# A factorisation-machine tower on one core: left factors copied to PSUM, and half of the low parts made by GpSimd between the row fetches

## The chip, the cores and the metric

The kernel runs on one core of a Trainium2 chip. A time is the device time of one execution in microseconds (us), on that core. The engines are named as in the profile: PE is TensorE's matmul, PEld its weight load, DVE is VectorE, ACT is ScalarE, POOL is GpSimd, SP is SyncE; SPq and POOLq are the queues' sequencers, on which DMAs are issued.

## The reference, cut to what matters

```
e = stack over f of tbl_f[ids[:, f]]             # 1024 x 39 x 16
x0 = xk = e
for (W, b) in ((w0, b0), (w1, b1), (w2, b2)):    # three interaction layers
    z  = relu(einsum('bhd,bkd,hks->bsd', x0, xk, W) + b)     # s = 128
    layers 1 and 2: xk = first 64 rows of z, the other 64 go to the output
    layer 3:        all 128 rows go to the output
logit = sum over d of the 64 + 64 + 128 output rows          # 1024 x 256
h = relu([logit, dense_ctx] @ W_top1 + b_top1)
h = relu(h @ W_top2 + b_top2)
y = h @ W_top3                                   # 1024 x 1
```

The costly part is each layer's sum over pairs (h, k): a product of two rows, element by element over (batch, d), then a contraction of all the products with W.

## The kernel before, in words

**Tiles and steps.** The batch of 1024 is cut into NBT = 8 batch tiles of 128, and each into TPB = 4 tiles of 4 of the 16 dimensions: 32 tiles, each with COLS = 512 columns (4 dimensions by 128 samples). Step (i, j) is the j-th step of batch tile i. In one step the kernel does layer 0 of tile t, layer 1 of tile t - 1 and layer 2 of tile t - 2 (the code counts the layers from 0, and so does this text from here on; the "layers 2 and 3" of the change are layers 1 and 2 here). Four steps make a period. On every engine the first and last batch tile are written out and those between are a loop.

**Groups.** The pairs of a layer are cut in chunks of up to 128 rows, and up to 4 chunks make a group. Layer 0 has 2 groups (4 and 3 chunks), layers 1 and 2 have 5 each, so a step has 12 groups, called here L0g0, L0g1, L1g0 to L1g4, L2g0 to L2g4. DVE makes a group's products in one instruction (`products`, L494): the left factor is one x0 row set, broadcast over the chunks, the right factor another tensor, and the result goes to one of the RING = 4 slots of `prod`, by the group's place in the step modulo 4. For layers 1 and 2 the left factor is `x0_spread[...][:, g, :]` in SBUF, so both inputs are in SBUF.

**Whole and split groups.** PE takes a whole group straight from `prod` with fp32 matmuls (L388, two instructions a chunk). Groups g = 1 and g = 3 of layers 1 and 2 are split: ACT rounds the product to a high part (`hi_part`, L580), DVE makes the low part as prod - hi (`lo_part`, L469), and PE does three short matmuls a chunk: two on the high part (L376, L378), and after a wait on `lo_made` one on the low part (L382). DVE issues the low part of group g behind the product of g + 1 (LO_LAG = 1). A slot of `prod` comes free when PE has used a whole group or when the low part of a split group is made.

**ACT's order.** ACT runs its work in a fixed order (`step`, L635): for each place it does `hi_part` if the group is split; at L1g0 it empties layer 2's result of the step before, at L1g2 it empties layer 0's result, copies a turned x0 tile (`take_x0`, L615) and, in step j = 1 alone, calls `order_rows(i + 1)` (L608): this waits until all 39 fields of batch tile i + 1 have been gathered, copies them three times to `emb`, and only then does ACT go on to the high part of L1g3. At L2g2 it empties layer 1's result. In steps 2 and 3 it also takes the small dense layers of batch tile i - 1.

**POOL.** GpSimd does nothing but fetch rows (`gather`, L330): for each batch tile it waits until `gathered` and `idx` are free (`emb_ready`), loads the 39 ids of 128 samples, and issues 39 indirect DMAs, one a field (L339).

**SP** issues all other DMAs in a fixed order: saving x0, x1 and x2 to DRAM, reading them back rotated (`x_rot`, L273) and spread (`x_spread`, L287 for x0's part and L290 for the other). The next spread for layer 1 waits until the last group of the current layer 1, L1g4, has been made (L309).

**PE** goes in order through layer 0, the turning of an x0 tile (L356), layer 1, layer 2, and in steps 2 and 3 the dense layers of the batch tile before (L398 to L417).

Of the kernel before, what the change touches and what calls it, by code (L numbers as in the profile page):

```python
# [48 lines left out]
SPLIT = (1, 3)  # L49
NSPLIT = len(SPLIT)  # L50
# [5 lines left out]
X0_SAVED = 4  # L56
assert PER_STEP % RING == 0 and NSPLIT % PARTS == 0 and CHK % WIDTH == 0 and NJ % WIDTH == 0

# [22 lines left out]
def number_groups():  # L81

    t = {k: {} for k in ("number", "split", "whole_held", "split_held", "part_held")}
    slots, parts, n = {}, [], 0
    for step in range(TILES + 2):
        for layer, _ in layers_of(step):  # L90
            for g in range(GROUPS[layer]):
                at, slot = (step, layer, g), slot_of(layer, g)
                t["number"][at], t["split"][at] = n, len(parts)
                if slot in slots:
                    kind, number = slots[slot]
                    t[kind][at] = number
                slots[slot] = ("whole_held", n)
                if is_split(layer, g):
                    if len(parts) >= PARTS:
                        t["part_held"][at] = parts[-PARTS]  # L100
                    slots[slot] = ("split_held", len(parts))
                    parts.append(n)
                n += 1
    return t
# [4 lines left out]
GROWTH = {k: TPB * (2 * NSPLIT if k in ("split", "split_held") else PER_STEP) for k in TABLE}  # L109
# [29 lines left out]
def build(nc, tables, ids, ident, w0a, w0b, w1, w2, w1s, w2s, biases, dense_t, wt1, wt1d, wt2, wt3, out):  # L139
    ctx = ExitStack()  # L140
    with ctx:
# [53 lines left out]
        h1_ps = pb("h1_ps", [P, TOP1 // P, BT])  # L195
        h2_ps = pb("h2_ps", [P, TOP2 // P, BT])
        y_ps = pb("y_ps", [1, COLS])
# [25 lines left out]
        group_made = sem("group_made")  # L223
        hi_made = sem("hi_made")
        lo_made = sem("lo_made")
        group_used = sem("group_used")
# [22 lines left out]
        def _(sp):  # L249
# [74 lines left out]
            sp.wait_ge(y_ready, NBT)  # L324
# [3 lines left out]
        @block.gpsimd  # L328
        def _(pool):
            def gather(b):  # L330

                if not known(b) or b > 0:
                    pool.wait_ge(emb_ready, REP0 * b)
                    pool.sem_inc(rows_free, 1)
                pool.dma_start(idx[:], ids[b]).then_inc(idx_landed, 16)  # L335
                pool.wait_ge(idx_landed, 16 * (b + 1))
                pool.sem_inc(ids_there, 1)
                for f in range(FIELDS):
                    pool.indirect_dma_start(gathered[:, f, :], None, tables[f],  # L339
                                            bass.IndirectOffsetOnAxis(idx[:, f:f + 1], 0)  # L340
                                            ).then_inc(rows_gathered, 16)

            gather(0)
            with pool.Fori(1, NBT) as b:
                gather(b)

        @block.tensor
        def _(pe):
# [11 lines left out]
            def interact(i, j, layer):  # L360
# [8 lines left out]
                for g in range(GROUPS[layer]):  # L369
                    if is_split(layer, g):  # L370
                        part = SPLIT.index(g) % PARTS
                        for c in chunks_of(layer, g):
                            k, n = c % WIDTH, SPLIT_CHUNKS.index(c)
                            if k == 0:
                                pe.wait_ge(hi_made, look_up("split", i, j, layer, g) + 1)
                            nc.tensor.matmul(z[layer][:], w_lo[:, layer - 1, n, :], hi[:, part, k, :],  # L376
                                             start=False, stop=False)
                            nc.tensor.matmul(z[layer][:], w_hi[:, layer - 1, n, :], hi[:, part, k, :],  # L378
                                             start=False, stop=False)
                            if k == 0:  # L380
                                pe.wait_ge(lo_made, look_up("split", i, j, layer, g) + 1)
                            mm = nc.tensor.matmul(z[layer][:], w_hi[:, layer - 1, n, :], lo[:, part, k, :],  # L382
                                                  start=False, stop=False)
# [9 lines left out]
            def top1(b):  # L393
                pe.wait_ge(pooled_ready, 2 * (b + 1))

# [67 lines left out]
        def _(dve):  # L463
            def lo_part(i, j, layer, g):

                part = SPLIT.index(g) % PARTS

                dve.wait_ge(hi_made, look_up("split", i, j, layer, g) + 1)
                nc.vector.tensor_tensor(lo[:, part], prod[:, slot_of(layer, g)], hi[:, part],  # L469
                                        ALU.subtract).then_inc(lo_made, 1)  # L470

            def products(i, j, layer):
# [7 lines left out]
                for g in range(GROUPS[layer]):  # L480
# [3 lines left out]
                    if split is not None:  # L484
                        dve.wait_ge(lo_made, split + 1)
                    c0, n = chunks_of(layer, g)[0], len(chunks_of(layer, g))
# [3 lines left out]
                    else:  # L490
                        rows = P
                        left = x0_spread[layer - 1][:, c0 // NJ:c0 // NJ + 1, :]
# [4 lines left out]
                    if is_split(layer, g - LO_LAG):  # L497
# [3 lines left out]
                for g in range(GROUPS[layer] - LO_LAG, GROUPS[layer]):  # L501
                    if is_split(layer, g):
# [67 lines left out]
        def _(act):  # L570
# [10 lines left out]

            def leave(i, j, layer):
# [52 lines left out]
            def step(i, j):  # L635
# [3 lines left out]
                for layer in range(3):  # L639
                    for g in range(GROUPS[layer]):  # L640
                        if is_split(layer, g) and tile_exists(i, j, layer):
# [21 lines left out]

            act.wait_ge(stage_landed, 32)
# [85 lines left out]
```

## Time and profile before

| | |
|---|---|
| median of 2 runs | 1436.35 us (1436.28 to 1436.42) |
| span of the profiled execution, first to last instruction | 1433.8 us |
| busy in the span: PE, DVE, POOL, ACT | 1298.1, 1194.8, 512.3, 418.6 us |
| mean granted TensorE clock in the span | 0.982 |
| one period of four steps in the steady part | 161.0 us |

The profiled execution's own time is known by its span alone; the 2.55 us by which the median of the runs is above it is what lies around the span. "Busy" is the time in which at least one instruction of the engine ran. The granted clock is a share of TensorE's full speed: 1.00 is 2.4 GHz and 0.50 is 1.2 GHz.

### The profile page before, as it was taken

To read this page: it belongs to the slowest core of one execution; us is meant where nothing else is said; L and a number is where in the kernel's file an instruction comes from. 1 tells how busy PE (TensorE), PEld (TensorE's weight loads), DVE (VectorE), ACT (ScalarE), POOL (GpSimd) and SP (SyncE) were. 2 spreads that over 40 slices of the span, in tenths; PEclk is the share of its full clock that TensorE was granted. 3 is DMA by queue.
4 is the path that set the end of the run, shared out by engine and by line. 5 is a ranking of instruction groups with operands and counts; after the bars stand their busy time and mean duration, and the time that the engine had idled before them with its cause. 6 is when DMAs were issued, how large, how long until landed. Compare 5 with 4: busy or idle time off the path is not lost.

```text
span 1433.8 us, 11303 instructions
## 1 busy us (share of the span) xinstructions
PE 1298.1 (91%) x4000; PEld 728.7 (51%) x4000; DVE 1194.8 (83%) x594; ACT 418.6 (29%) x402; POOL 512.3 (36%) x324
## 2 busy tenths in 40 slices
PE   0054999999999999999999999999999999999977
PEld 0022555555555555555555555555555555555544
DVE  0025889998999989998999989998999989998864
ACT  0102323323223332423223332423223332323211
POOL 6575884088104850088204850088200000000000
PEclk9987999999999999999999999999999999999998
DMA  4275799878788888788788878887788778885530
GB/s 136 39 149 120 158 196 198 194 156 180 167 178 168 169 173 186 164 164 173 165 178 173 166 171 187 166 166 171 165 176 174 163 163 189 174 172 111 131 70 1
DMA packets 65801, 225.86 MB, mean 158 GB/s; under 512 B 10315, under 2 KB 15563, under 8 KB 49398
## 3 DMA queue, kind: packets, MB, share of 16 engines
q1 hardware_dynamic: 55542, 222.87, 71.8%
q0 software_dynamic: 10240, 2.74, 1.9%
q8 instruction: 12, 0.20, 0.1%
q14 instruction: 7, 0.06, 0.0%
HBM read 212.06 MB, written 13.50 MB: 157 GB/s over the span
## 4 chain that ended last, share of the span: by engine, by line
PE 67%; DVE 13%; issue 6%; POOL 6%; DMA 5%; ACT 3%; SPq 0%; ACTq 0%; DVEq 0%; POOLq 0%
PE z L388 44%; DVE prod L494 8%; PE z L382 6%; PE z L378 6%; PE z L376 6%; POOL gathered L339 6%; DVE lo L469 3%; DMA x_dram<-x 2%; ACT emb L608 2%; DMA x_spread<-x_dram 2%; PE h_ps L398 1%; PE h_ps L409 1%; PE h_ps L400 1%; ACT hi L580 1%; DMA gathered<-tbl,idx 1%
## 5 line engine op out<-in xcount | busy, mean ns | idle before, releaser
L388 PE MATMUL z<-prod,w_sb 128*128 128x512 f32 (+1 forms) x1984 | 889.6, 597 | 35.2 <-DVE prod L494 35.2
L494 DVE TENSOR_TENSOR prod<-x_spread 128x2048 f32<-128x2048 f32 x320 | 724.4, 2287 | 103.8 <-PE z L388 80.9
L388 PEld LDWEIGHTS z<-prod,w_sb 128*128 128x128 f32 (+1 forms) x1984 | 375.6, 191 | 445.6 <-issue 432.6
L339 POOL DMA_INDIRECT gathered<-tbl,idx x312 | 507.3, 1626 | 150.2 <-issue 92.6
L580 ACT CAST hi<-prod 128x2048 fp32r<-128x2048 f32 x128 | 243.6, 1903 | 480.5 <-DVE prod L494 472.4
L469 DVE TENSOR_TENSOR lo<-prod,hi 128x2048 fp32r<-128x2048 f32 x128 | 292.5, 2285 | 25.0 <-ACT hi L580 25.0
L376 PE MATMUL z<-hi,w_lo 128*128 128x512 f32 x512 | 252.8, 494 | 15.0 <-ACT hi L580 15.0
L382 PE MATMUL z<-lo,w_hi 128*128 128x512 f32 x512 | 205.0, 400 | 18.1 <-DVE lo L469 17.1
L378 PE MATMUL z<-hi,w_hi 128*128 128x512 f32 x512 | 202.2, 395 | 0.0
L494 DVE TENSOR_TENSOR prod<-x,x_rot 117x2048 f32<-117x2048 f32 x64 | 126.6, 2020 | 76.8 <-DMA x_rot<-x_dram 76.8
L335 POOL DMA_DIRECT2D idx<-ids x8 | 4.7, 592 | 349.0 <-ACT emb L608 348.2
L376 PEld LDWEIGHTS z<-hi,w_lo 128*128 128x128 f32 x512 | 97.2, 190 | 62.1 <-issue 29.9
L382 PEld LDWEIGHTS z<-lo,w_hi 128*128 128x128 f32 x512 | 97.2, 190 | 50.1 <-DVE lo L469 29.0
L378 PEld LDWEIGHTS z<-hi,w_hi 128*128 128x128 f32 x512 | 97.5, 190 | 46.5 <-issue 29.9
L589 ACT ACTIVATE direct<-z,bias_sb 128x512 f32<-128x512 f32 x32 | 22.0, 687 | 305.2 <-PE z L388 305.2
L597 ACT ACTIVATE x<-z,bias_sb 64x512 f32<-64x512 f32 x64 | 43.6, 682 | 120.3 <-PE z L388 120.1
L356 PE MATMUL turned<-id_sb,emb 128*117 128x128 f32 x128 | 20.1, 282 | 60.9 <-ACT emb L608 60.9
L356 PEld LDWEIGHTS turned<-id_sb,emb 128*117 128x117 f32 x128 | 19.2, 189 | 75.5 <-issue 75.5
L608 ACT COPY emb<-gathered 128x624 f32<-128x624 f32 x24 | 29.5, 1298 | 61.2 <-DMA gathered<-tbl,idx 61.1
L599 ACT ACTIVATE direct<-z,bias_sb 64x512 f32<-64x512 f32 x64 | 43.6, 682 | 1.6
L518 DVE TENSOR_REDUCE part<-direct 128x128 f32<-128x512 f32 x32 | 33.9, 1058 | 6.2 <-ACT direct L589 6.2
L510 DVE TENSOR_REDUCE part<-direct 128x128 f32<-128x512 f32 x32 | 33.8, 1056 | 0.0
(20 smaller groups left out, 161.8 us busy)
## 6 DMA issues: line engine op xcount, KB each, us to landing
x_spread<-x_dram SPq DMA_DIRECT2D x64, 1280.0 KB, 11.9
x_spread<-x_dram SPq DMA_DIRECT2D x64, 1024.0 KB, 9.4
x_rot<-x_dram SPq DMA_DIRECT2D x96, 546.0 KB
x_dram<-x SPq DMA_DIRECT2D x64, 128.0 KB, 12.4
gathered<-tbl,idx POOLq DMA_INDIRECT x312
x_dram<-x SPq DMA_DIRECT2D x32, 156.0 KB
w_sb<-w SPq DMA_DIRECT2D x2, 768.0 KB, 10.3
wt_sb<-wt SPq DMA_DIRECT2D x2, 512.0 KB, 10.8
```

Of the source, the lines that this page charges most:

```text
L339: pool.indirect_dma_start(gathered[:, f, :], None, tables[f], bass.IndirectOffsetOnAxis(idx[:, f:f + 1], 0)).then_inc(rows_gathered, 16)
L356: mm = nc.tensor.transpose(turned[0:ROWS0, bank, d * BT:(d + 1) * BT], emb[:, q * DT + d, :], id_sb[:])
L376: nc.tensor.matmul(z[layer][:], w_lo[:, layer - 1, n, :], hi[:, part, k, :], start=False, stop=False)
L378: nc.tensor.matmul(z[layer][:], w_hi[:, layer - 1, n, :], hi[:, part, k, :], start=False, stop=False)
L382: mm = nc.tensor.matmul(z[layer][:], w_hi[:, layer - 1, n, :], lo[:, part, k, :], start=False, stop=False)
L388: mm = nc.tensor.matmul(z[layer][:], w[0:rows, n, :], prod[0:rows, slot_of(layer, g), c % WIDTH, :], start=(c == 0), stop=(c == chunks_of( ...
L469: nc.vector.tensor_tensor(lo[:, part], prod[:, slot_of(layer, g)], hi[:, part], ALU.subtract).then_inc(lo_made, 1)
L494: nc.vector.tensor_tensor(prod[0:rows, slot_of(layer, g), 0:n, :], left.to_broadcast([rows, n, COLS]), right, ALU.mult).then_inc(group_mad ...
L580: nc.scalar.copy(hi[:, SPLIT.index(g) % PARTS], prod[:, slot_of(layer, g)]).then_inc(hi_made, 1)
L597: nc.scalar.activation(x[on, :], zl[on, :], ACT.Relu, bias=b[on, :]).then_inc(ready, 1)
L599: nc.scalar.activation(direct[stay, jt % 4, :], zl[stay, :], ACT.Relu, bias=b[stay, :]).then_inc(direct_ready[layer], 1)
L608: nc.scalar.copy(emb[:, :, r * FIELDS:(r + 1) * FIELDS], gathered[:].rearrange("p f d -> p d f")).then_inc(emb_ready, 1)
```

## The change

DVE's products of layers 1 and 2 take the left factor from a new PSUM tensor `x0_slice` with two banks. ACT fills it, one copy of 128x512 a group (`take_slice`), 10 a step, issued one group ahead and held until DVE has made the group that used the bank before. The low part of g = 1 in layers 1 and 2 moves from DVE to POOL (`POOL_SPLIT`), with a semaphore of its own; g = 3 stays on DVE. To make room in PSUM the three dense layers share one bank (`top_ps`), and PE waits for the last y before it starts the next.

POOL no longer fetches 39 rows in one go: batch tiles 0 and 1 are fetched at the start, and from then on the fields of batch tile i + 2 are fetched in seven shares of at most six, each behind one low part, from step (i, 2) to step (i + 1, 1). The last share, fields 36 to 38, stands behind the low part of L1g1 in step (i + 1, 1). ACT's call of `order_rows` is where it was.

```diff
 SPLIT = (1, 3)
+POOL_SPLIT = (1,)
+SHARE = [range(6 * k, min(6 * k + 6, 39)) for k in range(7)] + [range(0)]
...
+SLICES = 2
...
-                t["number"][at], t["split"][at] = n, len(parts)
+                t["number"][at] = n
+                if layer > 0:
+                    t["slice"][at] = len(slices)
+                    if len(slices) >= SLICES:
+                        t["slice_held"][at] = slices[-SLICES]
+                    slices.append(n)
...
-                    slots[slot] = ("split_held", len(parts))
                     parts.append(n)
+                    mine = "pool_split" if g in POOL_SPLIT else "split"
+                    t[mine][at] = counts[mine]
+                    t["hi"][at] = len(parts) - 1
+                    slots[slot] = ("pool_held" if g in POOL_SPLIT else "split_held", counts[mine])
+                    counts[mine] += 1
...
-        h1_ps = pb("h1_ps", [P, TOP1 // P, BT])
-        h2_ps = pb("h2_ps", [P, TOP2 // P, BT])
-        y_ps = pb("y_ps", [1, COLS])
+        top_ps = pb("top_ps", [P, TOP1 // P, BT])
+        h1_ps = top_ps
+        h2_ps = top_ps[:, 0:TOP2 // P, :]
+        y_ps = top_ps[0:1, 0, :]
+        x0_slice = pb("x0_slice", [P, SLICES, COLS])
...
-            sp.wait_ge(y_ready, NBT)
+            sp.wait_ge(y_ready, NBT + 1)
...
-            def gather(b):
+            def lo_part(i, j, layer, g):
+                pool.wait_ge(hi_made, look_up("hi", i, j, layer, g) + 1)
+                nc.gpsimd.tensor_tensor(lo[:, SPLIT.index(g) % PARTS], prod[:, slot_of(layer, g)],
+                                        hi[:, SPLIT.index(g) % PARTS], ALU.subtract).then_inc(pool_lo_made, 1)
+            def fetch_ids(b):
                 if not known(b) or b > 0:
                     pool.wait_ge(emb_ready, REP0 * b)
@@ -335,14 +363,40 @@
                 pool.dma_start(idx[:], ids[b]).then_inc(idx_landed, 16)
                 pool.wait_ge(idx_landed, 16 * (b + 1))
                 pool.sem_inc(ids_there, 1)
-                for f in range(FIELDS):
+            def gather(fields):
+                for f in fields:
                     pool.indirect_dma_start(gathered[:, f, :], None, tables[f],
                                             bass.IndirectOffsetOnAxis(idx[:, f:f + 1], 0)
                                             ).then_inc(rows_gathered, 16)
-            gather(0)
-            with pool.Fori(1, NBT) as b:
-                gather(b)
+            def step(i, j, gathers):
+                if gathers and j == 2:
+                    fetch_ids(i + 2)
+                for layer in (1, 2):
+                    if tile_exists(i, j, layer):
+                        for g in POOL_SPLIT:
+                            lo_part(i, j, layer, g)
+                    if gathers:
+                        gather(SHARE[2 * ((j - 2) % TPB) + layer - 1])
+            fetch_ids(0)
+            gather(range(FIELDS))
+            fetch_ids(1)
+            gather(range(FIELDS))
+            step(0, 0, False)
+            step(0, 1, False)
+            with pool.Fori(0, NBT - 2) as i:
+                step(i, 2, True)
+                step(i, 3, True)
+                step(i + 1, 0, True)
+                step(i + 1, 1, True)
+            step(NBT - 2, 2, False)
+            step(NBT - 2, 3, False)
+            for j in range(TPB + 2):
+                step(NBT - 1, j, False)
...
-                                pe.wait_ge(hi_made, look_up("split", i, j, layer, g) + 1)
+                                pe.wait_ge(hi_made, look_up("hi", i, j, layer, g) + 1)
...
-                            if k == 0:
+                            if k == 0 and g in POOL_SPLIT:
+                                pe.wait_ge(pool_lo_made, look_up("pool_split", i, j, layer, g) + 1)
+                            elif k == 0:
                                 pe.wait_ge(lo_made, look_up("split", i, j, layer, g) + 1)
...
             def top1(b):
                 pe.wait_ge(pooled_ready, 2 * (b + 1))
+                pe.wait_ge(y_ready, b + 1)
...
-                dve.wait_ge(hi_made, look_up("split", i, j, layer, g) + 1)
+                dve.wait_ge(hi_made, look_up("hi", i, j, layer, g) + 1)
...
+                    on_pool = look_up("pool_held", i, j, layer, g)
+                    if on_pool is not None:
+                        dve.wait_ge(pool_lo_made, on_pool + 1)
...
-                        left = x0_spread[layer - 1][:, c0 // NJ:c0 // NJ + 1, :]
+                        dve.wait_ge(slice_made, look_up("slice", i, j, layer, g) + 1)
+                        bank = (NI * (layer - 1) + c0 // NJ) % SLICES
+                        left = x0_slice[:, bank:bank + 1, :]
...
-                    if is_split(layer, g - LO_LAG):
+                    if is_split(layer, g - LO_LAG) and g - LO_LAG not in POOL_SPLIT:
...
-                    if is_split(layer, g):
+                    if is_split(layer, g) and g not in POOL_SPLIT:
...
+            def take_slice(i, j, layer, g):
+                t = TPB * i + j - layer
+                if g == 0:
+                    act.wait_ge(spreads_landed[layer - 1], 32 * (t + 1))
+                held = look_up("slice_held", i, j, layer, g)
+                if held is not None:
+                    act.wait_ge(group_made, held + 1)
+                nc.scalar.copy(x0_slice[:, (NI * (layer - 1) + g) % SLICES, :],
+                               x0_spread[layer - 1][:, g, :]).then_inc(slice_made, 1)
...
+                        after = (layer, g + 1) if g + 1 < GROUPS[layer] else (layer + 1, 0)
+                        if 0 < after[0] < 3 and tile_exists(i, j, after[0]):
+                            take_slice(i, j, *after)
...
+            act.sem_inc(y_ready, 1)
```

## Rows read from the trace of the kernel before

**Rows 1.** The page: busy time by engine, share of the span, instructions.

```profile
PE 1298.1 (91%) x4000; PEld 728.7 (51%) x4000; DVE 1194.8 (83%) x594; ACT 418.6 (29%) x402; POOL 512.3 (36%) x324
```

**Rows 2.** Busy time in stretches; then granted clock, DMA share, GB/s.

```profile
core 0: us, PE busy (x) PEld busy (x) DVE busy (x) ACT busy (x) POOL busy (x), PEclk, DMA share, GB/s
230.00:301.00 71.00, 69.45 (x212) 39.00 (x211) 68.41 (x35) 24.68 (x22) 15.32 (x10) 1.00 0.83 175
301.00:462.00 161.00, 159.41 (x501) 89.86 (x500) 148.99 (x75) 51.98 (x50) 67.61 (x41) 1.00 0.80 172
945.00:1106.00 161.00, 159.46 (x501) 89.86 (x500) 148.97 (x75) 51.99 (x50) 56.81 (x34) 1.00 0.81 172
```

**Rows 3.** Groups of instructions: busy us, mean ns, idle before them and its releasers.

```profile
L494 DVE TENSOR_TENSOR prod<-x_spread 128x2048 f32<-128x2048 f32 x320 | 724.4, 2287 | 103.8 <-PE z L388 80.9 <-DMA x_spread<-x_dram 22.1
L469 DVE TENSOR_TENSOR lo<-prod,hi 128x2048 fp32r<-128x2048 f32 x128 | 292.5, 2285 | 25.0 <-ACT hi L580 25.0
L615 ACT COPY x<-turned 117x512 f32<-117x512 f32 x32 | 18.7, 585 | 2.3 <-PE turned L356 1.6
```

**Rows 4.** PE in step j = 1 of one period, in order of time.

```profile
757.28 0.40 PE L382 MATMUL z<-lo,w_hi 128*128 128x512 f32 x1
...
762.62 0.79 PE L376 MATMUL z<-hi,w_lo 128*128 128x512 f32 x1
...
765.75 7.03 PE L388 MATMUL z<-prod,w_sb 128*128 128x512 f32 x16
...
774.63 0.50 PE L382 MATMUL z<-lo,w_hi 128*128 128x512 f32 x1 [1.39 <-DVE lo L469]
```

**Rows 5.** ACT in the same step.

```profile
749.46 1.90 ACT L580 CAST hi<-prod 128x2048 fp32r<-128x2048 f32 x1 [1.64 <-DVE prod L494]
...
755.25 3.74 ACT L608 COPY emb<-gathered 128x624 f32<-128x624 f32 x3
758.90 1.90 ACT L580 CAST hi<-prod 128x2048 fp32r<-128x2048 f32 x1
```

**Rows 6.** DVE in another period (645.19), and in the same step.

```profile
645.19 1.05 DVE L510 TENSOR_REDUCE part<-direct 128x128 f32<-128x512 f32 x1
...
754.98 4.49 DVE L494 TENSOR_TENSOR prod<-x_spread 128x2048 f32<-128x2048 f32 x2
```

**Rows 7.** POOL: fetches of rows at different times, start and duration.

```profile
54.88 0.94 POOL L339 DMA_INDIRECT gathered<-tbl,idx  x1 [0.30 <-issue]
...
121.97 0.94 POOL L339 DMA_INDIRECT gathered<-tbl,idx  x1 [0.30 <-issue]
...
646.39 0.94 POOL L339 DMA_INDIRECT gathered<-tbl,idx  x1 [0.30 <-issue]
...
651.26 1.89 POOL L339 DMA_INDIRECT gathered<-tbl,idx  x1 [0.30 <-issue]
```

**Rows 8.** ACT after the two fetches it waited for, and the high part that follows.

```profile
57.27 3.51 ACT L608 COPY emb<-gathered 128x624 f32<-128x624 f32 x3 [44.53 <-DMA gathered<-tbl,idx]
...
131.15 3.51 ACT L608 COPY emb<-gathered 128x624 f32<-128x624 f32 x3 [16.52 <-DMA gathered<-tbl,idx]
134.57 1.89 ACT L580 CAST hi<-prod 128x2048 fp32r<-128x2048 f32 x1
```

**Rows 9.** PE after the second of these waits, up to layer 1's last group.

```profile
136.51 0.79 PE L376 MATMUL z<-hi,w_lo 128*128 128x512 f32 x1 [13.66 <-ACT hi L580]
...
143.27 9.74 PE L388 MATMUL z<-prod,w_sb 128*128 128x512 f32 x22
```

**Rows 10.** The granted clock in and behind that wait (columns as in rows 2).

```profile
136.00:142.00 6.00, 4.38 (x10) 2.98 (x11) 5.51 (x3) 0.46 (x1) 3.09 (x2) 0.50 0.05 5
```

**Rows 11.** DMA issues of SP in step j = 1 (SPq).

```profile
752.04 1.23 SPq L273 DMA_DIRECT2D x_rot<-x_dram  x3
...
759.56 0.54 SPq L287 DMA_DIRECT2D x_spread<-x_dram  x1
```

**Rows 12.** PE in the last steps: a wait for a low part.

```profile
1357.61 0.50 PE L382 MATMUL z<-lo,w_hi 128*128 128x512 f32 x1 [1.74 <-DVE lo L469]
```

More of the change, by code:

```diff
@@ L81, in number_groups @@
 def number_groups():
-    t = {k: {} for k in ("number", "split", "whole_held", "split_held", "part_held")}
-    slots, parts, n = {}, [], 0
+    t = {k: {} for k in ("number", "split", "whole_held", "split_held", "hi", "pool_split",
+                        "pool_held", "part_held", "slice", "slice_held")}
+    slots, parts, slices, n = {}, [], [], 0
+    counts = {"split": 0, "pool_split": 0}
     for step in range(TILES + 2):
@@ L107 @@
 TABLE = number_groups()
-GROWTH = {k: TPB * (2 * NSPLIT if k in ("split", "split_held") else PER_STEP) for k in TABLE}
+GROWTH = {k: TPB * PER_STEP for k in TABLE}
+GROWTH["hi"] = TPB * 2 * NSPLIT
+GROWTH["split"] = GROWTH["split_held"] = TPB * 2 * (NSPLIT - len(POOL_SPLIT))
+GROWTH["pool_split"] = GROWTH["pool_held"] = TPB * 2 * len(POOL_SPLIT)
+GROWTH["slice"] = TPB * 2 * NI
 for _k in TABLE:
@@ L223, in build @@
         group_made = sem("group_made")
+        slice_made = sem("slice_made")
         hi_made = sem("hi_made")
         lo_made = sem("lo_made")
+        pool_lo_made = sem("pool_lo_made")
         group_used = sem("group_used")
```

## The prediction, written before the changed kernel was run

> **What bounds the kernel now.** I began with the page's busy times and found PE busy for 91% of the span and DVE for 83% [rows 1]. An average over the span doesn't say which of the two a stage waits for, so I then took stretches of one period, 161 us. In the first steady one and in the last, 644 us later, PE is busy for 159.4 and 159.5 us, at full clock, and DVE for 149.0 [rows 2]. PE is the bound there: it is idle 1.6 us a period. Where those lie, the order of time tells: PE waits 1.39 us for the low part of L2g1, in the step in which ACT copies the fetched rows (3.74 us at 755.25) and so makes the high part of L1g3 late [rows 4, 5]. DVE's idle time ahead of its products is mostly a wait for PE, 80.9 of 103.8 us [rows 3]: it runs up to four groups ahead and then waits for a slot. So whatever relieves DVE can give back little more than PE's idle time.
>
> **What is taken off DVE.** Two low parts of 2.29 us a step [rows 3], 64 in all, or 146 us of DVE. In the steady part PE covers it: worth at most the 1.6 us a period. DVE's product with one input in PSUM has no row; I take the 2287 ns of the same shape from SBUF. Its ends are 0.6 us less and 0.6 us more (one 585 ns copy out of PSUM [rows 3], far too wide as a difference), 10 a step: 6 us against 7.6 us of slack (149.0 / 4 = 37.2 us a step, less 4.6, against 40.2). PE covers both ends.
>
> **What is put on ACT.** Ten copies of 128x512 a step. The nearest row is the 117x512 copy, 585 ns [rows 3]: 5.9 us a step on an engine that is busy 13 of 40.2 [rows 2]. Each is issued a group ahead, so DVE meets it done, as long as ACT isn't standing in a wait. The waits of ACT for PE (emptying z) are for work that also gives DVE its slot, and cost nothing. The wait for fetched rows is another matter, below.
>
> **What is put on POOL.** A low part has no row on POOL. DVE's own is 2.3 us. On the other side, POOL's fetches take 0.94 us with DVE idle (54.88) or in a reduction, which has one SBUF input (646.39), and 1.89 us beside DVE instructions with two (651.26) [rows 6, 7]. So POOL is slowed twofold by a shared path. Twice 2.3 is 4.6 us, and I take that, since the low part itself reads two inputs; as an upper end I double it again, 9.2. PE can stand it: in step j = 1 the high part of L1g1 is ready at 751.36 and the first matmul on its low part comes at 757.28 [rows 4, 5], a slack of 5.9 us. The GPSIMD Engine Reference of the Trainium skill, section 3.1, gives 4497 ns for an fp32 add of this length on GpSimd, about twice VectorE's; no run shows it yet, and by it the sum below would be 1 us lower.
>
> The shares of six fetches stand between the low parts. Beside PSUM products, which have one SBUF input as the reduction has, I take 0.94 + 0.30 us each: 4.6 + 7.5 = 12.1 us, against about 16 us from L1g1's high part to L2g1's (PE's first low-part matmuls stand 17.4 us apart, 1.4 of them a wait [rows 4]). At 1.89 us each it would be 17.7, and low parts of L2g1 would start late. What else uses the path are layer 0's products and the low part of g = 3, which DVE comes to after POOL has finished. On this the SBUF — State Buffer page of the Trainium skill, section Who interferes with whom, speaks against the change: whichever of two such instructions starts first holds the shared port for all of its length and the other fully blocks. DVE's 2285 to 2287 ns [rows 3] show nothing of it, being met by fetches alone; by the rule each meeting would hold DVE up to 4.6 us, still inside its slack of 7.6 a step, so the sum by the rule is the same and only the chance of the second rival rises.
>
> **The wait that the change adds.** This decides. Before, all 39 rows of a batch tile have long been fetched when ACT asks for them at 755.25 [rows 5]. Afterwards fields 36 to 38 are issued behind POOL's low part of L1g1 in the very step in which ACT asks. The chain, on the clock of rows 4 and 5: high part ready at 751.36; low part on POOL, 4.6: 756.0; three fetches of 0.94 + 0.30: 759.7, DVE being idle then; landing. The landing has two rows: 1.45 us after the last fetch's end when nothing else moves (54.88 + 0.94 to 57.27), and 8.24 us in traffic (121.97 + 0.94 to 131.15) [rows 7, 8]. Here the rotated reads issued at 752.04 are nearly over, and the spread that before comes at 759.56 [rows 11] can't be issued, as it waits for L1g4, which is stuck. I take 3 us, near the lower end: 762.7. ACT copies for 3.7: 766.4. Behind ACT's wait stand the slice of L1g4 and the high part of L1g3; DVE's next instruction is the product of L1g4, and behind it, in order, the low part of L1g3.
>
> What PE then needs has a model in this trace: at the start ACT waits in the same place, ends its copies at 134.66 and PE begins L1g4 at 143.27, 8.6 us later [rows 8, 9], at half speed (1.2 GHz) over that time [rows 10]. The changed order puts a slice and a product ahead of the low part: 0.6 + 2.3 + 2.3 = 5.2 us from ACT's end to the low part's, against 1.9 + 2.3 = 4.2, so 1 more: 9.6. PE begins L1g4 at 766.4 + 9.6 = 776.0, not 765.75 [rows 4]: 10.2 us late. PE doesn't make it up. The later 1.39 us wait goes, since DVE is ahead again by then. That leaves 8.9 us a period.
>
> It happens for batch tiles 2 to 7, 6 times: 53 us. With a low part of 2.3 us and a landing of 1.45 it is 8.9 - 2.3 - 1.55 = 5.0, or 30 us; with 4.6 and 8.24 it is 14.1, or 85.
>
> **Ends.** At the start POOL's low part waits for the second batch tile's fetches, but ACT waits for them too; a slice and a product more, 1 us. The stretch 230 to 301, where PE is idle 1.55 us [rows 2], may give that back. In the last steps PE waits for low parts, once 1.74 us at 1357.61 [rows 12]; a POOL low part is 2.3 longer: 2 us. PE's wait for y is for something long done. Together +2.
>
> **Sum.** 1433.8 + 53 + 2 = 1488.8 us of span; with the 2.55 us by which the median of the runs is above the profiled span: 1491.
>
> **The rivals.**
> 1. The wait is there but bites less: within 2% (28.7 us, or 4.4 a period with the 2 of the ends). It needs a low part near 2.3 us and a landing near 1.5. For it: the free landing; against: DVE does no better than 2.3 on an engine that this path slows twofold. It gives 1445 to 1465, say 1460.
> 2. POOL's low part takes longer than PE's slack of 5.9 us, or DVE and POOL hold each other up. At 6.9 us (three times DVE's) each of 64 low parts is late by 1 us and more, about 80 us, and the stall grows by 6 times 2.3: 1491 + 80 + 14 = 1585. Against it: three times is more than any slowing of POOL in the rows, and POOL's load of 9.2 + 9.75 x 1.24 = 21.3 us a step leaves it 19 idle.
> 3. The other side, no slower: the rows are there in time, and only the gain is left. Then PE's idle 1.6 us a period for 6 periods and the 1.55 of the stretch at 230 come back, less the 2 at the end: 1427, 0.6% faster. It decides at the landing: rows would have to be in by about 752.5 (10.2 us before 762.7), a microsecond after the high part on which POOL's low part waits. The order of issue excludes it, unless POOL starts a fetch before the low part ahead of it is done.
> 4. That the change doesn't do what it says: the slices leave POOL as slow as two SBUF inputs do (1.89 us). Then the six fetches ahead of the low part end 5 us later, and the stall grows by up to 5 us: 1491 + 30 = 1521. It is inside the range.
>
> **How the numbers follow.** Forecast with rival 4: 0.70. Rival 1: 0.10. Rival 2: 0.14. Rival 3: 0.06. The prediction is the likeliest case, 1491. The forecast's own range is 1468 (5.0 a period) to 1523 (14.1 a period); with rival 4 on top 1553. The range down to 1458 takes in half of rival 1, and up to 1560 the mild end of rival 2. Left out are rival 3, half of 1 and most of 2. A measurement of this kernel tells about 2% from no change: slower by more is the forecast and rival 2, 0.83; within 2% is rival 1 and 3, 0.15; faster by over 2% needs more than PE's idle time, 0.02.
>
> **What would show it.** In the changed profile ACT's copies of rows wait for the fetch in each of 6 periods, 4 to 13 us; PE is idle ahead of L376 in L1g3 of these steps and its clock is granted at 0.5 behind it; a period takes about 170 us, and steps 0, 2 and 3 take what they did. POOL's low part is 4.6 us and PE doesn't wait for it. The prediction is wrong if periods stay at 161 us, if PE waits for POOL's low part in every step, or if fetches in a share take 1.9 us beside PSUM products.

## The result, and the profile after

The changed kernel takes 1489.3 us (median of 2 runs, 1487.87 to 1490.73), 1.037 times the kernel before (95% interval 1.035 to 1.039): 53 us slower, where 1491 was forecast. Ratios leave out a run that is more than 1.5% above the fastest of the same kernel; this happened once, in no_slices_later below, whose time is the median of its other three runs. The profiled execution of the changed kernel took 1490.73 us, with a span of 1489.0.

The page of the changed kernel: busy time by engine, and the granted clock.

```profile
PE 1314.0 (88%) x4000; PEld 742.1 (50%) x4000; DVE 1059.8 (71%) x530; ACT 583.8 (39%) x722; POOL 667.1 (45%) x388
...
PEclk9989999899998999899998999999998999999997
```

DVE has 135 us less to do than in [rows 1] and the kernel is slower. The granted clock dips (an 8 among the nines) in five of the six periods in which ACT waits for rows, where it was full in the steady part [rows 2]. The same kernel in two stretches of 170 us (columns as in [rows 2]), the second a late one, in which no rows are fetched any more:

```profile
471.00:641.00 170.00, 161.40 (x499) 91.18 (x498) 131.35 (x67) 71.75 (x90) 85.01 (x48) 0.97 0.76 162
...
1151.00:1321.00 170.00, 170.00 (x539) 97.08 (x538) 142.79 (x72) 72.05 (x90) 36.55 (x9) 1.00 0.77 170
```

A period takes 170.7 us (ACT's copies of rows start at 619.71 and at 790.45) against 161.0, and PE is idle in some 9 us of each. In the second stretch, without a wait for rows, it is never idle. Here is the place, first on POOL, then on ACT:

```profile
777.49 4.54 POOL L355 TENSOR_TENSOR lo<-prod,hi 128x2048 fp32r<-128x2048 f32 x1 [6.21 <-ACT hi L642]
782.17 0.95 POOL L370 DMA_INDIRECT gathered<-tbl,idx  x1
783.42 0.95 POOL L370 DMA_INDIRECT gathered<-tbl,idx  x1 [0.30 <-issue]
784.67 0.94 POOL L370 DMA_INDIRECT gathered<-tbl,idx  x1 [0.30 <-issue]
...
775.51 1.90 ACT L642 CAST hi<-prod 128x2048 fp32r<-128x2048 f32 x1 [1.24 <-DVE prod L556]
...
790.45 3.52 ACT L681 COPY emb<-gathered 128x624 f32<-128x624 f32 x3 [9.27 <-DMA gathered<-tbl,idx]
793.87 0.58 ACT L652 COPY x_slice<-x_spread 128x512 f32<-128x512 f32 x1
794.39 1.89 ACT L642 CAST hi<-prod 128x2048 fp32r<-128x2048 f32 x1
```

and what it does to DVE and PE, the issue of the rotated reads by SP, and four stretches around it:

```profile
794.49 2.29 DVE L556 TENSOR_TENSOR prod<-x_slice,x_spread 128x2048 f32<-128x2048 f32 x1 [13.00 <-ACT x_slice L652]
...
796.34 0.79 PE L430 MATMUL z<-hi,w_lo 128*128 128x512 f32 x1 [7.20 <-ACT hi L642]
799.03 0.80 PE L438 MATMUL z<-lo,w_hi 128*128 128x512 f32 x1 [1.47 <-DVE lo L526]
...
803.46 7.13 PE L444 MATMUL z<-prod,w_sb 128*128 128x512 f32 x16
...
776.79 1.23 SPq L295 DMA_DIRECT2D x_rot<-x_dram  x3
...
786.00:790.00 4.00, 3.13 (x8) 1.11 (x6) 0.00 (x0) 0.00 (x0) 0.00 (x0) 1.00 0.48 94
790.00:794.00 4.00, 0.00 (x0) 0.00 (x0) 0.00 (x0) 3.55 (x4) 0.00 (x0) 0.93 0.00 0
794.00:798.00 4.00, 1.22 (x2) 0.50 (x2) 3.51 (x2) 3.36 (x4) 0.00 (x0) 0.50 0.00 0
798.00:802.00 4.00, 2.97 (x7) 2.42 (x8) 4.00 (x3) 0.59 (x1) 0.00 (x0) 0.50 1.05 230
```

The high part of L1g1 is ready at 777.41. PE begins L1g4 26.05 us later; before it was 765.75 - 751.36 = 14.39 [rows 4, 5]. Behind ACT's 9.27 us wait stand a slice, DVE's next product (13.00 us idle), and the high part of L1g3 (PE idle 7.20 us, then 1.47), and PE goes on at 1.2 GHz (0.50). The five other periods look the same: ACT waits 9.2 to 9.5 us for the rows. One detail doesn't fit the prediction: the last fetch's instruction on GpSimd ends at 785.61 and the rows are in at 790.45, 4.84 us later, just when the DMA engines have fallen idle (0.00 from 790 on).

The single operations came out as priced, or nearly (columns as in [rows 3]):

```profile
L556 DVE TENSOR_TENSOR prod<-x_slice,x_spread 128x2048 f32<-128x2048 f32 x320 | 726.1, 2287 | 313.2 <-PE z L444 175.9 <-ACT x_slice L652 137.3
L370 POOL DMA_INDIRECT gathered<-tbl,idx x312 | 371.8, 1192 | 93.6 <-issue 84.0 <-DMA idx<-ids 5.7
L355 POOL TENSOR_TENSOR lo<-prod,hi 128x2048 fp32r<-128x2048 f32 x64 | 290.6, 4540 | 685.2 <-ACT hi L642 685.1
...
L652 ACT COPY x_slice<-x_spread 128x512 f32<-128x512 f32 x320 | 187.2, 588 | 223.0 <-DVE prod L556 187.6 <-DMA x_spread<-x_dram 34.5
```

### The profile page after: what moved, and what is told of

Same layout as the page of the kernel before. It is cut to its first block, busy times and chain, and to the rows that moved or that the text cites. A ratio compares the mean times of both kernels' runs of the same rounds, so it can differ in the third digit from the quotient of the medians.

```text
span 1489.0 us, 12169 instructions
## 1 busy us (share of the span) xinstructions
PE 1314.0 (88%) x4000; PEld 742.1 (50%) x4000; DVE 1059.8 (71%) x530; ACT 583.8 (39%) x722; POOL 667.1 (45%) x388
## 4 chain that ended last, share of the span: by engine, by line
PE 41%; POOL 26%; issue 26%; DMA 3%; DVE 2%; ACT 2%; POOLq 0%; DVEq 0%; ACTq 0%
PE z L444 26%; POOL gathered L370 17%; POOL lo L355 9%; PE z L438 4%; PE z L430 4%; PE z L432 4%; DMA gathered<-tbl,idx 2%; DVE prod L556 1%; ACT emb L681 1%; PE top_ps L455 1%; DVE lo L526 1%; DMA idx<-ids 1%; PE top_ps L466 1%; ACT hi L642 1%; PE top_ps L457 1%
## 5 line engine op out<-in xcount | busy, mean ns | idle before, releaser
L556 DVE TENSOR_TENSOR prod<-x_slice,x_spread 128x2048 f32<-128x2048 f32 x320 | 726.1, 2287 | 313.2 <-PE z L444 175.9
L355 POOL TENSOR_TENSOR lo<-prod,hi 128x2048 fp32r<-128x2048 f32 x64 | 290.6, 4540 | 685.2 <-ACT hi L642 685.1
L370 POOL DMA_INDIRECT gathered<-tbl,idx x312 | 371.8, 1192 | 93.6 <-issue 84.0
L430 PE MATMUL z<-hi,w_lo 128*128 128x512 f32 x512 | 257.1, 502 | 44.9 <-ACT hi L642 44.9
L652 ACT COPY x_slice<-x_spread 128x512 f32<-128x512 f32 x320 | 187.2, 588 | 223.0 <-DVE prod L556 187.6
L438 PE MATMUL z<-lo,w_hi 128*128 128x512 f32 x512 | 210.0, 410 | 24.0 <-POOL lo L355 14.3
L432 PE MATMUL z<-hi,w_hi 128*128 128x512 f32 x512 | 207.6, 405 | 0.0
L430 PEld LDWEIGHTS z<-hi,w_lo 128*128 128x128 f32 x512 | 100.8, 197 | 97.2 <-ACT hi L642 52.4
L526 DVE TENSOR_TENSOR lo<-prod,hi 128x2048 fp32r<-128x2048 f32 x64 | 146.0, 2282 | 0.0
L580 DVE TENSOR_REDUCE part<-direct 128x128 f32<-128x512 f32 x32 | 33.9, 1060 | 8.2 <-ACT direct L662 8.2
## 6 DMA issues: line engine op xcount, KB each, us to landing
x_spread<-x_dram SPq DMA_DIRECT2D x64, 1024.0 KB, 12.2
```

The costliest lines, as they stand in the source:

```text
L355: nc.gpsimd.tensor_tensor(lo[:, SPLIT.index(g) % PARTS], prod[:, slot_of(layer, g)], hi[:, SPLIT.index(g) % PARTS], ALU.subtract).then_inc ...
L556: nc.vector.tensor_tensor(prod[0:rows, slot_of(layer, g), 0:n, :], left.to_broadcast([rows, n, COLS]), right, ALU.mult).then_inc(group_mad ...
L652: nc.scalar.copy(x0_slice[:, (NI * (layer - 1) + g) % SLICES, :], x0_spread[layer - 1][:, g, :]).then_inc(slice_made, 1)
```

## The experiments

Times are medians; each ratio is to the kernel before on the same chip.

### Is the wait for rows the whole loss?

**early_share**: nothing fetched in the step in which ACT asks.

```diff
-SHARE = [range(6 * k, min(6 * k + 6, 39)) for k in range(7)] + [range(0)]
+SHARE = [range(7 * k, 7 * k + 7) for k in range(3)] + [range(21 + 6 * k, 27 + 6 * k) for k in range(3)] + 2 * [range(0)]
```

> The changed kernel with one edit: the 39 fields are cut in shares of 7, 7, 7, 6, 6, 6, so that nothing is fetched in step (i + 1, 1), in which ACT asks for the rows. Theory (the wait for the last three rows is the whole loss): a period falls from 170.7 to PE's busy 159.4 us, six times 11.3 is 68 us, and the time is about 1421, below the kernel before. Rival (slices on ACT or low parts on GpSimd cost PE something of their own, and the wait for rows is only where it shows): a period stays at 161 us or more and the time at 1436 or more.

Measured: 1427.1 us, ratio 0.995 (0.993 to 0.997). The 62 us between it and the changed kernel are the wait's, so the rival is out as the cause of the loss. But 1427 isn't the 1421 expected: a period takes 160.8 us, not 159.4. ACT's 3.6 us of copies still stand ahead of L1g3's high part, and PE waits twice a period, 0.3 us for a low part of DVE and then 1.1 for one of GpSimd, though nothing but low parts stands in GpSimd's queue there:

```profile
286.51 0.50 PE L438 MATMUL z<-lo,w_hi 128*128 128x512 f32 x1 [1.07 <-POOL lo L355]
```

**rows_later**: the shares as in the change; ACT orders the rows later in its step.

```diff
                         if place == PLACE0[1] + LEAVE:
...
-                            if j == 1 and (not known(i) or i < NBT - 1):
-                                order_rows(i + 1)
...
                         if place == PLACE0[2] + LEAVE:
                             if tile_exists(i, j, 1):
                                 leave(i, j, 1)
+                            if j == 1 and (not known(i) or i < NBT - 1):
+                                order_rows(i + 1)
```

> The changed kernel with its shares as they are, and ACT's ordering of the rows moved from L1g2 to L2g2 of the same step, some 17 us later. Theory (the loss comes from what stands behind ACT's wait, not from late rows as such): ACT finds the rows landed, a period takes 159.4 to 161 us, 1421 to 1431 in all. Rival (fetches and low parts on GpSimd are what PE is held by): the time stays above 1436.

Measured: 1419.5 us, ratio 0.989 (0.987 to 0.991), a little under the range. GpSimd's program is that of the changed kernel. One steady period's stretch of it (columns as in [rows 2]):

```profile
461.00:621.00 160.00, 160.00 (x503) 90.36 (x502) 132.60 (x67) 72.83 (x91) 85.12 (x48) 1.00 0.82 173
```

PE is busy in all of it, GpSimd's low parts included. ACT's copies start at 444.40 and 603.50: a period of 159.1 us. So what is left of the rival, the 1.1 us above, also needs ACT's copies ahead of the high part.

### When do the rows land?

**one_last**: one field instead of three in the share behind the low part of L1g1.

```diff
-SHARE = [range(6 * k, min(6 * k + 6, 39)) for k in range(7)] + [range(0)]
+SHARE = [range(7 * k, 7 * k + 7) for k in range(2)] + [range(14 + 6 * k, 20 + 6 * k) for k in range(4)] + [range(38, 39), range(0)]
```

> The changed kernel with shares of 7, 7, 6, 6, 6, 6 and 1: one field instead of three behind the low part of L1g1 in step (i + 1, 1). Theory (the rows land a fixed time after the last fetch is made): two fetches of 1.25 us less, a period of 168.2 us, about 1474. Rival (the landing waits until the rotated reads ahead of it have drained, about 12 us after they were issued): the rows land when they did, and the time stays at 1489.

**paced_fetch**: no arithmetic on GpSimd, the same fetches at the same points.

```diff
-POOL_SPLIT = (1,)
+POOL_SPLIT = ()
...
-                        for g in POOL_SPLIT:
-                            lo_part(i, j, layer, g)
+                        pool.wait_ge(hi_made, look_up("hi", i, j, layer, 1) + 1)
+                        pool.sem_inc(paced, 1)
```

> The changed kernel with all low parts on DVE; GpSimd fetches the same shares at the same points, each still behind a wait for the high part of g = 1, but does no arithmetic. Theory (the low part is 4.5 us of the chain from high part to landed rows): a period of 166.2 us plus at most 1.6 us that DVE gives back, 1462 to 1472. Rival (landing is set by the traffic ahead): 1489, as the rows land when they did. Second rival (GpSimd's arithmetic itself is the loss): 1436 or less.

Measured: 1489.7 us (1.038, 1.036 to 1.040) and 1491.2 us (1.039, 1.037 to 1.040). Neither two fetches less nor the low part's 4.5 us brought anything: the theory fell, twice, and with it the chain by which the prediction had got its number. In one_last, then in paced_fetch: the last fetch, SP's rotated reads, ACT's copies.

```profile
780.72 0.96 POOL L370 DMA_INDIRECT gathered<-tbl,idx  x1 [0.15 <-issue]
...
775.27 1.23 SPq L295 DMA_DIRECT2D x_rot<-x_dram  x3
...
788.09 3.51 ACT L681 COPY emb<-gathered 128x624 f32<-128x624 f32 x3 [8.37 <-DMA gathered<-tbl,idx]
```

```profile
781.85 0.94 POOL L371 DMA_INDIRECT gathered<-tbl,idx  x1 [0.30 <-issue]
...
778.01 1.23 SPq L296 DMA_DIRECT2D x_rot<-x_dram  x3
...
790.20 3.52 ACT L682 COPY emb<-gathered 128x624 f32<-128x624 f32 x3 [9.39 <-DMA gathered<-tbl,idx]
```

Counted from the last fetch's end the rows land after 4.84, 6.41 and 7.41 us (changed kernel, one_last, paced_fetch; over all six periods 4.7 to 5.0, 6.2 to 7.0 and 7.4 to 7.8). Counted from the issue of the rotated reads, 1.6 MB, they land after 13.7, 12.8 and 12.2 (13.5 to 13.9, 12.8 to 13.3 and 12.2 to 13.1). The second count differs by about 1 us from kernel to kernel, the first by up to 3: the reads look like the better clock, which isn't yet a proof. So the next two take the reads away.

**rot_held**: the changed kernel, with the rotated reads of that step held until the rows are in. **rot_held_one** is the same hold on one_last.

```diff
                     sp.sem_inc(rot_free, 1)
+                    if j == 1 and (not known(i) or i < NBT - 1):
+                        sp.wait_ge(rows_gathered, 16 * FIELDS * (i + 2))
+                        sp.sem_inc(rows_in, 1)
                     rotate_x0(i, j, -1)
```

> The changed kernel; in step (i, 1) SP issues the three rotated reads only when the rows of batch tile i + 1 have landed, so that they are not in the DMA engines ahead of the last fetches. Theory (the rows wait for the rotated reads ahead of them, which is why neither fewer fetches nor no low part brought them in sooner): they land 1.5 us after the last fetch, 3.3 us sooner than in the changed kernel, 6 times: about 1469. Rival (the landing is late for another reason): 1489 or more.

> The same hold, with one field instead of three in the last share. Theory (with the traffic gone the chain is low part, fetch, landing, each in full): another 2.5 us less a period than with three, 5 us less than with one field and no hold: about 1459 to 1462. Rival: as with three fields and the hold, since fetches don't count.

Measured: 1468.4 us (1.021, 1.019 to 1.024) and 1453.7 us (1.012, 1.010 to 1.014). The last fetch and ACT's copies, in rot_held, then in rot_held_one:

```profile
772.82 0.95 POOL L374 DMA_INDIRECT gathered<-tbl,idx  x1 [0.30 <-issue]
...
775.28 3.54 ACT L685 COPY emb<-gathered 128x624 f32<-128x624 f32 x3 [5.96 <-DMA gathered<-tbl,idx]
```

```profile
763.68 0.96 POOL L374 DMA_INDIRECT gathered<-tbl,idx  x1
...
766.23 3.59 ACT L685 COPY emb<-gathered 128x624 f32<-128x624 f32 x3 [3.53 <-DMA gathered<-tbl,idx]
```

Now the rows land 1.51 and 1.59 us after the last fetch (1.4 to 1.6 in all six periods), as at the idle start [rows 7, 8], and two fetches less are worth 14.7 us, six times 2.45. So the prediction's chain of fetches and landing is real, but only once the reads are gone; in the changed kernel it lies beneath them. rot_held_one came out 5 us under its range; why it is 36 us faster than one_last, and not 30, stays open. The hold also moves SP's save of x1, which stands behind the rotated reads in its queue, so it is shown for the two together: 1.6 MB of reads and a save of 128 KB.

### What GpSimd's low part can and can't do to PE

**no_slices_later**: rows_later, with both inputs of the products in SBUF.

```diff
-                            take_slice(i, j, *after)
...
-                        dve.wait_ge(slice_made, look_up("slice", i, j, layer, g) + 1)
-                        bank = (NI * (layer - 1) + c0 // NJ) % SLICES
-                        left = x0_slice[:, bank:bank + 1, :]
+                        left = x0_spread[layer - 1][:, c0 // NJ:c0 // NJ + 1, :]
```

> The changed kernel with ACT's ordering of the rows at L2g2 (1419.5 us, PE busy in all of a steady period), and without slices: products read both inputs from SBUF, ACT copies nothing to PSUM; GpSimd still makes the low part of g = 1. Theory A (GpSimd is slowed twofold beside such products, as its fetches were): a low part of about 9 us, 3 us over the 5.9 us that PE can stand, 64 times: about 1610. Theory B (whoever starts first holds the port for its whole length): a low part of 4.5 us that waits up to 2.3 us to start, and products that take up to 4.5 us longer beside it; late by at most 1 us a low part: 1420 to 1485.

Measured: 1577.6 us (1.099, 1.091 to 1.107). Its products and GpSimd's low parts, count, then min/median/max of one in ns:

```profile
L554 DVE TENSOR_TENSOR prod<-x_spread x320: 2270/2280/6612, 106.9 to 1546.7; 128x2048 f32<-128x2048 f32 x160
...
L355 POOL TENSOR_TENSOR lo<-prod,hi x64: 4485/5798/13104, 123.6 to 1538.1; 128x2048 fp32r<-128x2048 f32 x64
```

The median product is untouched and the longest is 4.3 us longer, nearly one low part of 4.5. Of the 320 products 59 are longer than 4 us; each of them began while a low part was running and ended 2.15 us after it. That is the hold of theory B, not an even slowing. The time is nearer to A's, because the waits run both ways. DVE, then GpSimd, about one of the longest low parts:

```profile
257.08 6.68 DVE L554 TENSOR_TENSOR prod<-x_spread 128x2048 f32<-128x2048 f32 x3
263.69 2.28 DVE L526 TENSOR_TENSOR lo<-prod,hi 128x2048 fp32r<-128x2048 f32 x1
...
257.30 13.02 POOL L355 TENSOR_TENSOR lo<-prod,hi 128x2048 fp32r<-128x2048 f32 x1
```

Four DVE instructions follow each other without a gap until 265.97; the low part, begun 0.2 us after the first, ends 4.4 us behind the last of them, so it sat out all four. PE waits for GpSimd's low parts in 107 us altogether. The SBUF — State Buffer page of the Trainium skill, section Who interferes with whom, has it that the one that starts first keeps the shared port for its whole length. The 59 long products agree; the low part of 13.02 us goes further, having let three later instructions in ahead of it. With slices no product is over 2.3 us, and that is what they buy: 158 us here.

**double_lo_later**: rows_later, each GpSimd low part made twice.

```diff
                 pool.wait_ge(hi_made, look_up("hi", i, j, layer, g) + 1)
+                nc.gpsimd.tensor_tensor(lo[:, SPLIT.index(g) % PARTS], prod[:, slot_of(layer, g)],
+                                        hi[:, SPLIT.index(g) % PARTS], ALU.subtract).then_inc(pool_lo_first, 1)
+                pool.wait_ge(pool_lo_first, look_up("pool_split", i, j, layer, g) + 1)
```

> The changed kernel with ACT's ordering of the rows at L2g2, with slices, and each low part of GpSimd made twice, the second counting. It measures PE's slack for a low part, read from the trace as 5.9 us. Theory: two take 9.2 us, 3.3 us over the slack, 64 times, about 1420 + 210 = 1630, with PE waiting for GpSimd at each. Rival (the engines run ahead while PE waits, so that the loss shrinks): under 1530.

Measured: 1694.1 us (1.179, 1.176 to 1.181). PE's matmul on the low part, by form:

```profile
L442 PE MATMUL z<-lo,w_hi 128*128 128x512 f32 x512 | 239.3, 467 | 208.2 <-POOL lo L359 208.2
```

The 208.2 us are 57 waits. Their median is 3.3 us, and 9.2 less the slack of 5.9 is 3.3: the slack is read right (four longer waits, of 7.6 to 14.9 us, lift the mean to 3.65). The rest of the 275 us isn't in these waits. The mean clock is down to 0.927, and DVE's own low parts of g = 3, which now meet GpSimd's, take 3.26 us on average, up to 6.3; what each of the two costs wasn't separated.

### Which part of the change earns anything?

**slices_only**: `POOL_SPLIT = ()`, and GpSimd fetches each batch tile in one go, as before.

```diff
-POOL_SPLIT = (1,)
+POOL_SPLIT = ()
...
+            with pool.Fori(1, NBT) as b:
+                fetch_ids(b)
+                gather(range(FIELDS))
```

> Only the first half of the change: products of layers 1 and 2 read the left factor from PSUM slices that ACT copies; all low parts are on DVE and GpSimd fetches each batch tile in one go, as before. Theory (slices are free, and leave GpSimd's port alone): fetches beside these products take 0.94 us in place of 1.89, the second batch tile's rows land some 8 us earlier at the start and the time falls by 3 to 4 us to about 1432; steady periods stay at 161 us. Rival (ACT's copies come late for DVE): periods over 161 us and a time above 1436.

Measured: 1432.7 us, ratio 0.998 (0.997 to 0.999), the time expected, but by two differences that nearly cancel. The rows of the second batch tile, which ACT copied from 131.15 in [rows 8], are in at

```profile
121.53 3.53 ACT L671 COPY emb<-gathered 128x624 f32<-128x624 f32 x3 [5.07 <-DMA gathered<-tbl,idx]
```

and PE turns the x0 tile of step (1, 1) at 262.60, 7.3 us earlier than before (269.94). But the steady periods take 161.8 us, not the expected 161.0. DVE's product of L1g4 now waits 2.1 us for a slice that stands behind ACT's copies, and PE waits twice, 0.3 us and then

```profile
770.37 0.50 PE L428 MATMUL z<-lo,w_hi 128*128 128x512 f32 x1 [1.53 <-DVE lo L516]
```

Six times 0.8 us take back more than half of the 7.3. So the rival was partly right.

**before_rows_later** is the kernel before with ACT's ordering moved as in rows_later and nothing else; **slices_rows_later** is slices_only with the same move.

```diff
                         if place == PLACE0[2] + LEAVE:
                             if tile_exists(i, j, 1):
                                 leave(i, j, 1)
+                            if j == 1 and (not known(i) or i < NBT - 1):
+                                order_rows(i + 1)
```

> The kernel before, with one edit: ACT's ordering of the rows moved from L1g2 to L2g2 of the same step. It tells how much of the 16 us that the same move leaves the changed kernel ahead of the kernel before needs slices and GpSimd's low parts. Theory (PE's 1.6 us of idle time a period come from ACT's copies of rows ahead of L1g3's high part): the idle time goes, 6 times 1.5, about 1427. Rival (DVE's load causes it): 1436, and only the relief of DVE takes it away.

> Slices from ACT, all low parts on DVE, fetches in one go, and ACT's ordering of the rows at L2g2: the 1410.1 us kernel plus slices. Theory (in steady periods PE is busy in all of the time in both, so slices have nothing left to give, and GpSimd's low parts in the first steps are what the 1419.5 us kernel loses): 1410, within 3 us. Rival (slices themselves cost the 9 us between 1410.1 and 1419.5, as DVE waits for ACT's copies in the first steps): 1416 to 1420.

Measured: 1410.1 us (0.984, 0.982 to 0.985) and 1413.8 us (0.985, 0.983 to 0.986). The first is the fastest kernel of all. Its periods take 159.5 us (430.71 to 590.25), which is what was expected; the other 16 us, which were not, are the start: PE turns the x0 tile of step (1, 1) at 253.47, 16.5 us earlier. There ACT no longer blocks L1g3 while it waits for the second batch tile: PE is busy in 196.0 us of the stretch 60 to 290, against 182.8 before, and the wait of 13.66 us in [rows 9] is gone. The second kernel, with slices, came out just over the 3 us that its theory allowed and under its rival's 1416. Its median is 3.7 us above the first; against the kernel before on its own chip it is 1.4 us, and the intervals overlap, so whether slices cost anything here isn't shown. Low parts on GpSimd with fetches in shares cost another 5.7 us by the medians, to 1419.5 (ratio 0.989 against 0.985). So once the ordering is moved, no part of the change earns anything. In rows_later PE waits twice at the start for low parts, 5.00 us and

```profile
154.91 0.80 PE L438 MATMUL z<-lo,w_hi 128*128 128x512 f32 x1 [6.44 <-POOL lo L355]
```

where in before_rows_later it waits 1.74 us and

```profile
141.98 0.52 PE L382 MATMUL z<-lo,w_hi 128*128 128x512 f32 x1 [1.73 <-DVE lo L469]
```

**ids_later**: rows_later with the load of the ids behind that low part.

```diff
-                if gathers and j == 2:
-                    fetch_ids(i + 2)
...
+                    if gathers and j == 2 and layer == 1:
+                        fetch_ids(i + 2)
```

> The kernel with slices, low parts on GpSimd and rows ordered at L2g2 (1419.5 us), with GpSimd's load of the ids moved behind the low part of L1g1 in step (i, 2), so that this low part doesn't wait for it. Theory (the 6.4 us wait of PE at 154.91 us of that trace is a low part queued behind the ids of the third batch tile): 4.5 us less, since a low part of 4.5 us instead of 2.3 stays: 1415. Rival (the wait just moves to the next fetch): 1419.

Measured: 1431.8 us (0.996, 0.995 to 0.997), 12 us worse. The wait moved, as the rival had it, but the time is 12 us over the rival's too: the six fetches now wait 10.7 us for the ids, and the next low part stands behind them. GpSimd, then PE:

```profile
164.71 0.98 POOL L370 DMA_INDIRECT gathered<-tbl,idx  x1 [10.70 <-DMA idx<-ids]
...
176.53 0.79 PE L438 MATMUL z<-lo,w_hi 128*128 128x512 f32 x1 [4.50 <-POOL lo L355]
```

By the last copies of rows it is 9.8 us behind rows_later; another 5 us are lost in the last steps, at a lower clock (0.91 against 0.96 over the last 170 us of each). Why the end suffers wasn't settled.

## Why the prediction came out right, and where it was wrong

**PE bounds the steady part, and a relieved DVE gives back 1.6 us a period at most.** Right: 159.1 us a period with PE never idle. But before_rows_later has 159.5 with all the work still on DVE, so of those 1.6 us all but some 0.4 never needed the relief; they came from ACT's copies, the cause the prediction had named.

**Prices.** The slice, 588 ns for 585; the product from PSUM, 2287 ns for 2287; fetches, 0.94 us beside PSUM products; GpSimd's low part, 4.54 us for 4.6. The last number was got by doubling DVE's time for a slowing by the shared path. The low part takes 4.54 us also where no DVE instruction with two SBUF inputs runs beside it, so this is GpSimd's own speed, and the doubling hit it by luck. The GPSIMD Engine Reference of the Trainium skill, section 3.1, has 4497 ns for an fp32 add of this length; the 4540 ns agree within 1%.

**The landing.** This is the step that failed. The prediction said that the rotated reads are nearly over, and let the rows land 3 us after the last fetch. They landed 4.84 us after it, and not by that clock: they waited for the reads, so that two of the three fetches (2.5 us) or the low part (4.5 us) could go with no effect (one_last, paced_fetch). With the reads (and the save behind them) out of the way the landing is 1.5 us, and the two fetches count in full (rot_held, rot_held_one); that the low part's 4.5 us then do too was not run.

**From ACT's end to L1g4.** 9.6 us forecast, 803.46 - 793.97 = 9.5 measured, at 1.2 GHz nearly throughout, after the model of [rows 8 to 10]. A period is 9.75 us longer, not 8.9: the landing adds 1.8, and 1.0 of it comes back in slightly shorter links and in waits that go away later in the period.

**The ends.** Forecast +2 together, measured -3.3. PE turns the x0 tile of step (1, 1) at 266.32 instead of 269.94, 3.6 us early, since fetches beside PSUM products are faster and the second batch tile's rows are in at 123.31. The prediction had applied this speed to the shares and not to the start (with the low parts left on DVE, in slices_only, the start gains 7.3 us). From there to the end it is 58.8 us more, six times 9.75 and 0.3: the longer low part costs PE 2.1 us, as forecast (3.88 for the 1.74 of [rows 12]), but other waits of the last steps shrink:

```profile
1413.95 0.79 PE L438 MATMUL z<-lo,w_hi 128*128 128x512 f32 x1 [3.88 <-POOL lo L355]
```

So the sum is 58.5 - 3.6 + 0.3 = 55.2 us of span for a forecast 55: the steady periods' 5 us too little (six times 0.85) and the ends' 5 us too much cancel. That the total is right to 2 us is luck; the place and the kind of the loss are not.

**The rivals.** The rows were not in time. In the steady periods GpSimd's low part kept within PE's slack; at the start (4.9 and 3.9 us) and in the last steps PE did wait for it. DVE and GpSimd don't hold each other up in the changed kernel (no product over 2.3 us, no low part of GpSimd over 4.6), as argued, but what happens when they do is worth 158 us.

## What to carry to other kernels

Before work is moved to an idle engine, list what else stands in the in-order queues around it: here ACT's fixed place for one wait decided between 1489 and 1419 us, and moving that wait in the kernel before, with no other change, gave the best kernel, 1410. A landing time is set by the transfers ahead of it as well as by its own issue, so a chain that reads "issue plus latency" is to be tested by shortening each link. When DVE and GpSimd must run together, give DVE's two-input instructions one input in PSUM.

## What the runs showed of the hardware that I had not expected

Small fetches of rows that are in within 1.6 us on idle DMA engines land 4.7 to 7.8 us after the last of them when 1.6 MB of reads were issued on another queue 4 to 8 us before it; one last fetch or three makes no difference to the time then. And a GpSimd instruction that meets DVE products with two SBUF inputs holds single ones up by as much as 4.3 us and is itself stretched from 4.5 to as much as 13.1 us, sitting out up to four DVE instructions, while the median product shows nothing of it: only the extremes, or the mean (3006 ns), give it away.
